# Down products of a mixture-of-experts stage as three f16 products, inputs split by ScalarE and GpSimd

**Profiler page.** How to read it: one execution, slowest core, us unless ns; L and a number is a source line. 1 busy time by engine, 2 the same in 40 slices (tenths; PEclk the granted TensorE clock), 3 DMA queues, 4 the chain that set the end, 5 groups by cost and what they waited for, 6 DMA issues and landing times.

```text
span 204.9 us, 8075 instructions; the slowest of 8 cores (200.2 to 204.9 us)
## 1 busy us (share of the span) xinstructions
PE 186.6 (91%) x3439; PEld 133.5 (65%) x3439; DVE 146.3 (71%) x387; ACT 149.3 (73%) x253; POOL 99.3 (48%) x110
## 2 busy tenths in 40 slices
PE   8779987789979599998999999999999999999994
PEld 8646523325446367675776777666666689999994
DVE  0887579888899759897898988715132578777673
ACT  2378998998988949875768777688877856554661
POOL 8610776598999999999999800000000031400000
PEclk9999999999999969999999999999999999999999
DMA  5993869537023744644482663533420000000000
GB/s 145 251 312 146 133 200 146 68 102 205 5 67 90 203 136 96 167 81 166 132 200 82 158 155 96 119 106 113 120 84 6 0 5 0 5 0 16 2 3 13
DMA packets 15780, 21.17 MB, mean 103 GB/s; under 512 B 3328, under 2 KB 9856, under 8 KB 15360
## 3 DMA queue, kind: packets, MB, share of 16 engines
q1 hardware_dynamic: 15600, 20.45, 39.3%
q10 hardware_dynamic: 144, 0.21, 0.6%
HBM read 14.69 MB, written 4.39 MB: 93 GB/s over the span
## 4 chain that ended last, share of the span: by engine, by line
PE 57%; DVE 19%; ACT 13%; issue 7%; DMA 2%; ACTq 0%; DVEq 0%
PE psO L1477 12%; DVE mx L986 10%; PE psS L1391 8%; PE psM L1560 7%; PE psS L1431 6%; PE psS L1546 5%; PE psM L1338 3%; ACT xn L799 3%; PE psS L1322 3%; DMA xs<-x 2%; DVE mx L973 2%; ACT prob L703 2%; PE psO L1546 2%; PE psS L1362 1%; PE psM L1546 1%
## 5 line engine op out<-in xcount | busy, mean ns | idle before, releaser
L799 ACT ACTIVATE xn<-psS 128x1024 f32<-128x1024 f32 x64 | 65.2, 1023 | 21.9 <-PE psS L1391 21.3
L986 DVE TENSOR_REDUCE mx<-psM 128x1 f32<-128x512 f32 x90 | 57.5, 683 | 8.1 <-PE psM L1338 7.0
L1338 PE MATMUL psM<-kst,qb 64*128 64x512 f16 x112 | 41.6, 388 | 5.4 <-DVE mx L973 2.8
L1477 PE MATMUL psO<-xn,V 128*17 128x128 f32 x1024 | 41.4, 277 | 1.1 <-issue 0.9
L1431 PE MATMUL psS<-qb,kst 64*128 64x128 f16 x512 | 36.5, 218 | 0.0
L1391 PE MATMUL psS<-acur,pst 48*128 48x64 f16 x768 | 30.8, 192 | 2.9 <-issue 2.2
L1391 PEld LDWEIGHTS psS<-acur,pst 48*128 48x128 f16 x768 | 21.0, 95 | 13.2 <-issue 10.4
L1477 PEld LDWEIGHTS psO<-xn,V 128*17 128x17 f32 x1024 | 22.8, 97 | 9.3 <-issue 3.2
L188 POOL TENSOR_TENSOR newton<-rstd 128x1 f32<-128x1 f32 x6 | 1.2, 193 | 54.4 <-DVE rstd L169 54.1
L1431 PEld LDWEIGHTS psS<-qb,kst 64*128 64x128 f16 x512 | 24.2, 95 | 0.1
L852 ACT ACTIVATE G<-psS,b1s 128x128 f32<-128x128 f32 x43 | 15.5, 367 | 10.3 <-DVE hid L1178 5.1
(11 more groups left out here) (219 smaller groups left out, 322.7 us busy)
## 6 DMA issues: line engine op xcount, KB each, us to landing
pst<-p_parts SPq DMA_DIRECT2D x12, 256.0 KB, 3.7
p_parts<-pp SPq DMA_DIRECT2D x6, 512.0 KB, 5.5
w1raw<-w SPq DMA_DIRECT2D x5, 512.0 KB, 10.8
pst<-w SPq DMA_DIRECT2D x4, 512.0 KB, 4.2
kst<-pst SPq DMA_DIRECT2D x12, 128.0 KB, 4.5
pst<-p_parts SPq DMA_DIRECT2D x12, 128.0 KB, 3.3
xs<-x SPq DMA_DIRECT2D x4, 256.0 KB, 5.3
p_parts<-pp SPq DMA_DIRECT2D x4, 256.0 KB, 3.1
```

Of the source, the lines that this page charges most:

```text
L799: nc.scalar.activation(ET[:, k % 2, :], psS[:, k % 2, :], ACT.Exp).then_inc(s["exps"], 1)
L986: nc.vector.reduce_max(mx[:, job.m:job.m + 1], max_banks[job.bank], AX_X).then_inc(s["mxused"], 1)
L1338: nc.tensor.matmul(out, qb[side, n, gr].rearrange("p z i -> p (z i)"), kst[side, gr, cols(c)], start=True, stop=True).then_inc(s["mxs"], 1)
L1477: ins = nc.tensor.matmul(psO[32 * r:32 * r + VW, a * P:(a + 1) * P], V[:, j, at, :], ET[:, k % 2, at * P:(at + 1) * P], start=j == 0 and a ...
```

**Old kernel.**

| | before |
|---|---|
| time, median of 3 | 206.79 us (205.2 to 207.2) |
| profiled execution: its time, its span on the slowest core | 206.67 us, 204.9 us |
| TensorE (PE) busy over the span | 186.6 us (91%) |
| ScalarE (ACT) busy | 149.3 us (73%) |
| VectorE (DVE) busy | 146.3 us (71%) |
| GpSimd (POOL) busy | 99.3 us (48%) |
| 160 to 175 us: PE, DVE, ACT, POOL busy | 14.25, 11.12, 9.01, 2.86 us |
| 175 to 190 us: PE, DVE, ACT, POOL busy | 14.86, 11.29, 8.39, 1.71 us |

**Computes.**

```python
x = x + attention(layernorm(x))            # 2048 tokens, width 128, 16 heads, a relation bias
x = x + ffn(layernorm(x))

def ffn(x):                                # 8 experts, F = 512, top 2 of 8 by a small router
    ...
    for e in range(E):
        x12 = jnp.einsum('bsd,df->bsf', x, W1[e]) + b1[e]     # the "up" products
        x1, x2 = jnp.split(x12, 2, axis=-1)
        g = x1 * gelu_kernel(x2)
        y = jnp.einsum('bsf,fd->bsd', g, W2[e]) + b2[e]       # the "down" products
        output = output + y * expert_mask[:, :, e][:, :, None]
    return output
```

**Patch.** The scale of W1 goes from 64 to 8 and W2 gets one of 64. W2 is loaded into four buffers that W1 has left, and GpSimd makes its high and low f16 parts (`split_w2`). VectorE writes the gated hidden columns as f32 into one of four buffers; for every two blocks ScalarE makes the high part by a 128x256 copy to f16 (`hidden_high`) and GpSimd the low part by a subtraction (`hidden_parts`); the last expert's second half is split into two single blocks. `down` becomes three f16 products. It runs eight blocks behind the hidden columns (DOWN_LAG) instead of on the following blocks, and `gather` moves with it. GpSimd's two roots for the router stand between its subtractions.

```diff
...
 XS_RAW = OWN_RAWS
 LN_EPS, ROUTER_EPS = 1e-5, 1e-6
 GELU_CUBE, GELU_SCALE = 0.044715, 0.7978845608028654
-WSCALE = 64.0
+WSCALE, W2_SCALE = 8.0, 64.0
+HIDDEN_KEPT = 4
 BH = H + HPS
 FIRST = [("ident", P), ("wkC", D), ("bkC", 1), ("bqS", GROUPS), ("qmask", 1), ("zmask", GH), ("relI", 3), ("relJ", 3), ("gateT", 2 * H), ("relb", 3),
...
         w1p = prob[:, :, :, :, :].rearrange("p t c r k -> p (t c r k)").bitcast(F16).rearrange(
             "p (e a n) -> p e a n", e=E, a=2)
-        w2s = pst[:, 1].rearrange("p b k -> p (b k)").bitcast(F32).rearrange("p (e n d) -> p e n d", e=E, n=FT)
+        w2p = pst[:, 1].rearrange("p b k -> p (b k)").rearrange("p (e a m) -> p e a m", e=E, a=2)
+        in_ex = ex[:, :, :, :, :].rearrange("p t a e n -> p (t a e n)")
+        hidp = in_ex[:, 0:HIDDEN_KEPT * F].bitcast(F16).rearrange("p (u a m) -> p u a m", u=HIDDEN_KEPT, a=2)
+        hidf = in_ex[:, HIDDEN_KEPT * F:].rearrange("p (u m) -> p u m", u=HIDDEN_KEPT)
         xs_tail, xT_tail = xs[:, T - 2 * F // D:, :].rearrange("p t d -> p (t d)"), xT[:, S - 2 * F:]
         hid_raw = hid[:, :, :, :].rearrange("p a n k -> p (a n k)")
+        w2_raws = [w1raw[:, (i + 1) % OWN_RAWS, :] for i in range(4)]
+        W2_FREE = (2, 3, 4, E)
         raws = [*(w1raw[:, i, :] for i in range(OWN_RAWS)), xs_tail, xT_tail, hid_raw, w1raw[:, 0, :]]
         names = ["first", "later", "bn", "rs", "xn", "xn_act", "tr", "xt", "kc", "kh", "kl", "units", "w_small", "w_q",
...
             t, e = divmod(rest, E)
             return t, e, ft, rest
+        def hidden_whole(to, lo, hi):
+
+            return hidf[:, to % HIDDEN_KEPT, lo * P:hi * P]
+
+        def hidden_part(to, part, lo, hi):
+
+            return hidp[:, to % HIDDEN_KEPT, part, lo * P:hi * P]
+
         def place(t, c):
             return 2 * half_of(t, c)
...
                         sp.wait_ge(s["scores"], 2 * T)
                     else:
                         sp.wait_ge(s["w2_in"], 16 * i)
+                    sp.wait_ge(s["w_lo"], W2_FREE[i])
                     some = slice(i * E // W2_PIECES, (i + 1) * E // W2_PIECES)
-                    sp.dma_start(w2s[:, some], w2[some].rearrange("e (n p) d -> p e n d", p=P)).then_inc(s["w2_in"], 16)
+                    sp.dma_start(w2_raws[i].rearrange("p (e n d) -> p e n d", e=E // W2_PIECES, n=FT),
+                                 w2[some].rearrange("e (n p) d -> p e n d", p=P)).then_inc(s["w2_in"], 16)
                 first_highs(0, 0, 0)
                 lows_behind(0, 0, 0)
...
                 pool.wait_ge(s["lo"], place(1, 1) + 2)
                 for e in range(3, E):
                     split_w1(e)
-                for roots in ("rs1", "hrs1"):
-                    improve_root_beside(nc, pool, s[roots], g, QT - 1)
+
+                def split_w2(i):
+
+                    raw = w2_raws[i]
+                    pool.wait_ge(s["w2_in"], 16 * (i + 1))
+                    nc.gpsimd.tensor_scalar(raw, raw, W2_SCALE, 1.0, ALU.mult, ALU.mult).then_inc(s["w2_sc"], 1)
+                    if i == 0:
+                        pool.wait_ge(s["scores"], 2 * T)
+                    pool.wait_ge(s["w2_sc"], i + 1)
+                    raw = raw.rearrange("p (e m) -> p e m", e=E // W2_PIECES)
+                    some = slice(i * E // W2_PIECES, (i + 1) * E // W2_PIECES)
+                    nc.gpsimd.tensor_copy(w2p[:, some, 0, :], raw).then_inc(s["w2_hi"], 1)
+                    pool.wait_ge(s["w2_hi"], i + 1)
+                    nc.gpsimd.tensor_tensor(w2p[:, some, 1, :], raw, w2p[:, some, 0, :], ALU.subtract).then_inc(s["w2_lo"], 1)
+
+                for i in range(W2_PIECES):
+                    split_w2(i)
+
+                def hidden_parts(i, to, lo, hi):
+
+                    pool.wait_ge(s["hid_hi"], i + 1)
+                    nc.gpsimd.tensor_tensor(hidden_part(to, 1, lo, hi), hidden_whole(to, lo, hi), hidden_part(to, 0, lo, hi),
+                                            ALU.subtract).then_inc(s["hid_lo"], 1)
+
+                pool.wait_ge(s["scores"], 3 * T + JC)
+                beside = {PIECE_OF[LAST_AT[at] // 2]: roots for at, roots in (("token_root", "rs1"), ("router_root", "hrs1"))}
+                for i, (to, lo, hi) in enumerate(HIDDEN_PIECES):
+                    if i in beside:
+                        improve_root_beside(nc, pool, s[beside[i]], g, QT - 1)
+                    hidden_parts(i, to, lo, hi)
             @block.scalar
             def _(act):
...
                 beside = {LAST_AT["copy_transposed"]: copy_transposed, LAST_AT["copy_tokens"]: copy_tokens,
                           LAST_AT["router_gelu"]: router_gelu, LAST_AT["copy_hidden"]: copy_hidden,
                           LAST_AT["sigmoid"]: sigmoid}
-                for n in range(HIDDEN):
-                    gelu(n)
+
+                def hidden_high(to, lo, hi):
+                    act.wait_ge(s["hd"], FT * to + hi)
+                    if to >= HIDDEN_KEPT:
+                        act.wait_ge(s["yps"], to - HIDDEN_KEPT + 1)
+                    nc.scalar.copy(hidden_part(to, 0, lo, hi), hidden_whole(to, lo, hi)).then_inc(s["hid_hi"], 1)
+
+                act.wait_ge(s["scores"], 3 * T + JC)
+                for n in range(HIDDEN + 2):
+                    if n < HIDDEN:
+                        gelu(n)
                     if n in beside:
                         beside[n](UNITS - 1 if n == LAST_AT["copy_transposed"] else QT - 1)
+                    for to, lo, hi in HIDDEN_PIECES:
+                        if n == FT * to + hi + 1:
+                            hidden_high(to, lo, hi)
             @block.vector
             def _(dve):
...
                     dve.wait_ge(done, 12)
                     nc.vector.tensor_tensor(wts[:, t, :], a, chosen[:, t, :], ALU.mult).then_inc(s[f"w{t}"], 1)
                     dve.wait_ge(s[f"w{t}"], 1)
-                    nc.vector.tensor_scalar(down_wts[:, t, :], wts[:, t, :], 1.0 / WSCALE, None, ALU.mult).then_inc(s["wd"], 1)
+                    nc.vector.tensor_scalar(down_wts[:, t, :], wts[:, t, :], 1.0 / (WSCALE * W2_SCALE), None, ALU.mult).then_inc(s["wd"], 1)
                 def copy_weights(t):
                     dve.wait_ge(s["wT_ps"], t + 1)
...
                     t, e, ft, to = hidden(n)
                     dve.wait_ge(s["x1ps"], n + 1)
                     dve.wait_ge(s["gl"], n + 1)
-                    if ft == 0 and to >= 2:
-                        dve.wait_ge(s["yps"], to - 1)
-                    nc.vector.scalar_tensor_tensor(hid[:, to % 2, ft, :], banks[X1_BANKS[n % PACE]][:, 0:P],
+                    if to >= HIDDEN_KEPT and ft % 2 == 0:
+                        dve.wait_ge(s["hid_lo"], PIECE_OF[2 * (to - HIDDEN_KEPT) + ft // 2] + 1)
+                    nc.vector.scalar_tensor_tensor(hidden_whole(to, ft, ft + 1), banks[X1_BANKS[n % PACE]][:, 0:P],
                                                    b1s[:, e, ft:ft + 1], G[:, n % PACE, :], ALU.add,
                                                    ALU.mult).then_inc(s["hd"], 1)
...
                 dve.wait_ge(s["av"], STEPS)
                 dve.wait_ge(s["o_ps"], UNITS - 1)
                 nc.vector.tensor_copy(osb[:, :], psO[:, 0:VH * P]).then_inc(s["osb"], 1)
-                dve.wait_ge(s["w_lo"], XS_RAW + 3)
+                dve.wait_ge(s["scores"], 3 * T + JC)
                 for n in range(HIDDEN):
                     t, e, ft, to = hidden(n)
                     gated_hidden(n)
...
                         normalize(UNITS - 1)
                     if n in beside:
                         beside[n](last)
-                    if ft == FT - 2 and to > 0:
-                        gather(to - 1)
+                    if n in GATHER_AFTER:
+                        gather(GATHER_AFTER[n])
+                gather(QT * E - 2)
                 gather(QT * E - 1)
             @block.tensor
...
                 def down(to, ft):
                     t, e = divmod(to, E)
-                    pe.wait_ge(s["hd"], FT * to + ft + 1)
+                    for i, (whose, lo, hi) in enumerate(HIDDEN_PIECES):
+                        if whose == to and lo == ft:
+                            pe.wait_ge(s["hid_lo"], i + 1)
                     if t == 0 and e % (E // W2_PIECES) == 0 and ft == 0:
-                        pe.wait_ge(s["w2_in"], 16 * (e * W2_PIECES // E + 1))
+                        pe.wait_ge(s["w2_lo"], e * W2_PIECES // E + 1)
                     if to == 0 and ft == 0:
                         pe.wait_ge(s["b2_in"], 1)
                     if to > 0 and ft == 0:
                         pe.wait_ge(s["acc"], to)
-                    ins = nc.tensor.matmul(banks[SUM_BANK][:, 0:P], hid[:, to % 2, ft, :], w2s[:, e, ft, :],
-                                           start=ft == 0, stop=ft == FT - 1)
+                    here = slice(ft * P, (ft + 1) * P)
+                    for k, (part, wpart) in enumerate(((0, 0), (0, 1), (1, 0))):
```

(32 more changed lines are left out.)

**Effect.** Run time went up by 3.9%.

The kernel became slower: 213.3 us median (211.7 to 214.8, 4 runs) against 206.16 us for the kernel before on the same chip (205.2 to 207.2). The ratio is 1.039, with a 95% interval of 1.033 to 1.045. Some executions fall into a slower state of the chip whatever the kernel, and the ratio leaves these out, so it is a little above the quotient of the two medians, here and in the experiments. The forecast of 204.3 us was on the other side, and the range of 201.3 to 207.6 us did not hold the time.

A forecast was written before the change was run, and what follows sets the result against it. From about 160 us on the experts, bound by TensorE, were taken to bound the kernel. A gain of 2.9 us less 0.4 us for roots and end gave 206.8 - 2.5 = 204.3 us, range 201.3 to 207.6 us.

The forecast's parts named there:

- The step that failed: W2's split on GpSimd, four times about 4.2 us, idle after 117 us, ends before the experts need it; no cost given.
- The TensorE term: Down products: six f16 at 0.33 us replace 0.50 us, taking 5.3 us from TensorE over 32 pairs of blocks.
- the sum: Expert stage: 32 pairs of blocks at about 1.08 us in place of 1.17, 2.9 us gained.
- The roots and the subtractions: GpSimd's two roots wait among the subtractions and hold some up, up to 1 us.
- ScalarE as the next limit: Expert stage: ScalarE's gelus and copies take 0.97 to 1.11 us a pair of blocks, plus router work.
- The forecast's rival: Expert stage: ScalarE's copies, waiting for VectorE, delay gelus; 1.25 us a pair, 209.4 us; chance 0.15 for slower by over 1%.
- The end: After the last blocks: a copy and a subtraction add about 0.7 us, though blocks in front are paid by the lag.

**Why the prediction was wrong.**

**Main cause.** The change made the kernel 7.1 us slower (medians of 206.2 and 213.3 us), mostly outside the products it was meant for. GpSimd splits W2 into f16 parts during the last attention steps, in twelve instructions of 1.04 to 2.14 us. While one of them runs, VectorE's instructions with two inputs in SBUF, and its `tensor_scalar` of 8 columns and more from SBUF to SBUF, do not get on: one of 0.20 us took 2.16 us. VectorE was just then at the router of the first 128 tokens and at attention outputs, for which TensorE waits in order; on the slowest core those waits came to 5.6 us (3.5 + 1.3 + 0.8), on the mean of the cores to 4.0 us. The attention steps, from the first to the last exponential, took 103.0 us instead of 98.2. With the split left out they took 98.2 again and the kernel 209.2 us; with the split alone added to the kernel before, they took 101.4 and the kernel 210.0 us; with the split's instructions cut to a quarter of their length, 98.7 and 209.35 us. Of the 4.8 us the waits are 3.8 us. The rest falls together with 3 to 10 us on each core in which TensorE's granted clock was at half, during or shortly after those waits; without the split, and with it in short instructions, the clock stayed full in this stretch. No run parts the clock from the waits. The Trainium skill, page "SBUF — State Buffer", section "Who interferes with whom", describes this lock of the port pair that VectorE and GpSimd share; the traces agree with it in which instructions were held and in how long.

**The step that failed.** The prediction said that W2's split, "four times about 4.2 us on an engine that was idle after 117 us, ends before the experts need it". That was true, the last part was ready at 158.6 us and the experts began at 164.9 us on the slowest core. But the split was priced only by who reads its result, and so put at nothing; it cost 4.8 us in the attention steps. An engine that is idle has a price beyond that, when its instructions take a port from a neighbour that works on a chain.

**The TensorE term.** Six f16 products of 128 columns were to take 0.33 us in place of the 0.50 us of four f32 instructions, once for every two blocks. That held where they followed without a wait (0.34 us); behind a wait they took 0.49, and TensorE waited more. From 1.17 us for two blocks the forecast went to 1.08, 2.9 us for the whole stage. Measured in the last blocks, two blocks took 1.13 us, and the stage of 64 blocks, from the first to the last gelu, did not get shorter: 40.4 us became 41.7 on the six cores at full clock. One part of this is the wait for the gather out of the one PSUM bank of the sums, 2.6 us before the last gelu (0.4 before the change). The new order put only two blocks of up products between an expert's last down product and the next one's first, where there had been three. With three blocks between them the stage took 39.3 us and the kernel 211.2 us, and two blocks took 1.00 us. This wait was no term of the sum.

**The roots and the subtractions.** The roots were said to hold up some subtractions, and up to 1 us was named for it. Without GpSimd's subtractions the stage took 39.0 us instead of 41.7. The traces, laid side by side, put about 0.5 us of these 2.7 at the first root, 3.2 us long, behind which a subtraction that TensorE waits for stands in line. The other 2.2 us fall where the subtractions, 0.67 us each, hold VectorE's router instructions for the second 128 tokens: eight of them took 2.8 us longer in sum, and the gathers stand behind them on VectorE. It is the main cause once more, on a smaller scale; the sum had no term for it, and no run parts it from the queue.

**ScalarE as the next limit.** The prediction took 1.08 us for two blocks from ScalarE's gelus and copies. Its single costs were nearly right (0.399 us for a copy against 0.37), but ScalarE did not bind the stage: with the gather's wait taken away two blocks took 1.00 us with all copies in place, TensorE's pace. The forecast's rival, that the copies hold the gelus up, was not what happened either.

**The end.** A copy and a subtraction behind the last columns were put at 0.7 us, partly paid by the lag. The end from last gelu to last gather grew by 1.9 us, from 1.6 to 3.5, and without any subtraction it was still 3.5 us. It is mostly the lag of eight blocks that stands there, two experts' down products and gathers one after another through one bank: with one expert left for after the last block it was 2.6 us, though the blocks in front then grew by 1.6 us.

**Added up.** 4.8 us in the attention steps, 1.6 in the blocks and 1.9 at the end are 8.3 us of the 8.4 us by which the mean span grew in the profiled executions; the medians of the times differ by 7.1 us. The 1.6 us in the blocks are what is left when the waits and the holds are set against the shorter products; 0.3 of them come from the two cores on which the half clock reached into the blocks.

**What to carry to other kernels.**

Work on GpSimd is not free because GpSimd is idle: look at what VectorE does in the same microseconds, and whether its instructions read two tiles from SBUF or run `tensor_scalar` between SBUF tiles on somebody's chain. Where both must run, cut GpSimd's instructions short: the same work in quarters took GpSimd 21.9 us instead of 16.9, and cost the kernel 0.6 us instead of 4.8 in that stage. Short ones still hold a neighbour that runs beside many of them, as the 0.67 us subtractions did. When a product gets cheaper, recount the waits that its length used to cover, above all the hand-over of a single PSUM bank, and what a longer lag leaves for the end.

**What the runs showed of the hardware.**

- A held VectorE instruction ended 0.01 to 0.08 us after the GpSimd instruction beside it, and showed the whole hold as its own duration in the profile (2.16 us for 64 columns), not as idle time. A wait view of VectorE alone does not show it; a duration that has grown tenfold does.
- Beside the same GpSimd instructions a VectorE reciprocal from SBUF kept its 0.55 us, a `tensor_scalar` of one column its 0.15 us, and a sum of one PSUM and one SBUF input its 0.17 us.
- The idle time also cost TensorE its clock for a while, on all eight cores of the changed kernel: after the waits of 140 to 160 us the granted clock of core 3 was 0.81 of the full 2.4 GHz from 160 to 175 us, as a mean of stretches at full and at half of it. The chain of waits of the kernel after (core 3) shows what sixteen products took at full clock and then at half:

```profile
136.49 0.56 PE psO L1534 x16
...
160.48 0.98 PE psO L1534 x16
```
